# A Mamba and mixture-of-experts kernel: the first half of dt is copied out of its PSUM bank once, and Relu and Abs are made from the copy

## The edit

The first half leaves the bank by one activation, Identity with the bias, into tmpB; `act_dt` is raised after it. In `softplus` of that half Relu goes from tmpB to tmpA, Abs is made in place in tmpB, and a new semaphore, `act_abs`, orders Exp behind Abs. The second half is as before.

```diff
-        act_dbc, act_dt = sem("act_dbc"), sem("act_dt")
+        act_dbc, act_dt, act_abs = sem("act_dbc"), sem("act_dt"), sem("act_abs")
...
                 t = M if v == 0 and h else F
-                e.activation(tmpA[:, h, :], t[:, :], ACT.Relu, bias=dt_bias(v % 2, h))
-                e.activation(tmpB[:, h, :], t[:, :], ACT.Abs, bias=dt_bias(v % 2, h)).then_inc(act_dt, 1)
+                if h:
+                    e.activation(tmpA[:, h, :], t[:, :], ACT.Relu, bias=dt_bias(v % 2, h))
+                    e.activation(tmpB[:, h, :], t[:, :], ACT.Abs, bias=dt_bias(v % 2, h)).then_inc(act_dt, 1)
+                else:
+                    e.activation(tmpB[:, h, :], t[:, :], ACT.Identity, bias=dt_bias(v % 2, h)).then_inc(act_dt, 1)
 
             def softplus(v, h):
                 e.wait_ge(act_dt, 2 * v + h + 1)
+                if h == 0:
+                    e.activation(tmpA[:, h, :], tmpB[:, h, :], ACT.Relu)
+                    e.activation(tmpB[:, h, :], tmpB[:, h, :], ACT.Abs).then_inc(act_abs, 1)
+                    e.wait_ge(act_abs, v + 1)
                 e.activation(tmpB[:, h, :], tmpB[:, h, :], ACT.Exp, scale=-1.0).then_inc(act_exp, 1)
```

## What the kernel has to compute

```python
def mamba(x, in_w, conv_w, conv_b, x_w, dt_w, dt_b, A_log, Dp, out_w):
    xz = x @ in_w.T
    xi, z = jnp.split(xz, 2, axis=-1)            # 256 features each
    xi = silu(causal_conv4(xi, conv_w) + conv_b)
    dt, Bm, Cm = jnp.split(xi @ x_w.T, [8, 8 + 16], axis=-1)
    delta = jax.nn.softplus(dt @ dt_w.T + dt_b)
    A = -jnp.exp(A_log)
    # h_t = h_(t-1) * exp(delta_t A) + (delta_t xi_t) B_t ;  y_t = h_t . C_t
    y = scan(...) + xi * Dp
    return (y * silu(z)) @ out_w.T
# out = x + xn + combine(mamba_f(ln(xn)), mamba_b(ln(xn) reversed)) + experts(xn)
```

## Baseline

| | |
|---|---|
| time, median of 3 runs | 967.52 us (966.24 to 972.04) |
| profiled execution: its own time, span | 972.05 us, 970.3 us |
| VectorE (DVE) busy | 880.2 us, 91% |
| TensorE (PE) busy | 833.9 us, 86% |
| GpSimd (POOL) busy | 806.4 us, 83% |
| ScalarE (ACT) busy | 700.7 us, 72% |

### Profiler output for the unedited kernel

One profiled execution on the slowest core, in us unless ns is written; L12 is line 12 of the kernel. 1 busy time (PEld: TensorE's weight loads), 2 busy tenths in 40 slices (PEclk: granted clock), 3 DMA queues, 4 the chain that ended last, 5 costly groups with the idle time before them and its releaser, 6 DMA issues.

```text
span 970.3 us, 10705 instructions
## 1 busy us (share of the span) xinstructions
PE 833.9 (86%) x3003; PEld 335.4 (35%) x3003; DVE 880.2 (91%) x621; ACT 700.7 (72%) x1171; POOL 806.4 (83%) x454
## 2 busy tenths in 40 slices
PE   8788877886588988999898999989899899699577
PEld 5234322231133533444243444435343342124122
DVE  4899789998798899999799898998989899987987
ACT  4897864746458889887979789798887868374640
POOL 0479666999999989998698888988888899999993
PEclk9878889888798999999899998999999898888898
DMA  6667242343174537364463546555363434624300
GB/s 201 197 194 187 82 130 56 134 119 109 68 182 133 138 105 213 93 180 116 157 159 96 164 119 195 136 160 134 99 173 108 148 90 138 148 82 138 88 0 12
DMA packets 91309, 125.57 MB, mean 129 GB/s; under 512 B 8041, under 2 KB 62698, under 8 KB 87154
## 3 DMA queue, kind: packets, MB, share of 16 engines
q1 hardware_dynamic: 88464, 120.15, 44.2%
q0 software_dynamic: 2048, 4.20, 1.3%
q10 hardware_dynamic: 738, 0.53, 0.2%
HBM read 77.53 MB, written 14.29 MB: 95 GB/s over the span
## 4 chain that ended last, share of the span: by engine, by line
PE 27%; issue 14%; ACT 9%; POOL 8%; DVE 2%; ACTq 0%; POOLq 0%
PE y L580 9%; POOL hs L1300 5%; PE front L518 4%; PE in_b L556 3%; ACT L899 3%; ACT dA L890 2%; PE moe L721 2%; DVE hs L1087 2%; PE front L549 1%; PE front L626 1%; PE front L531 1%; PE moe L674 1%; POOL gu_w L1290 1%; PE moe L679 1%; PE front L592 1%
## 5 line engine op out<-in xcount | busy, mean ns | idle before, releaser
L1300 POOL TENSOR_TENSOR hs<-hs,C_rep 128x1024 f32<-128x1024 f32 x253 | 591.9, 2357 | 76.5 <-DVE hs L1087 42.1
L1068 DVE TENSOR_TENSOR in_b<-in_b,B_rep 128x1024 f32<-128x1024 f32 x256 | 300.6, 1219 | 57.0 <-PE in_b L556 53.6
L890 ACT ACTIVATE dA<-delta_rep,A_sb 128x511 f32<-128x511 f32 x512 | 333.7, 715 | 16.5 <-DVE hs L1087 8.9
L580 PE MATMUL y<-hs,cst 128*32 128x512 f32 x1024 | 280.0, 670 | 27.7 <-POOL hs L1300 15.9
L1087 DVE TENSOR_TENSOR_SCAN hs<-dA,in_b 128x1024 f32<-128x1024 f32 x128 | 285.3, 2269 | 6.3 <-PE y L580 6.3
L1085 DVE TENSOR_TENSOR_SCAN hs<-dA,in_b 128x1024 f32<-128x1024 f32 x128 | 285.2, 2268 | 4.2 <-PE y L580 4.2
L556 PE MATMUL in_b<-du,cst 128*128 128x512 f32 x256 | 146.4, 655 | 31.4 <-DVE hs L1087 22.9
L580 PEld LDWEIGHTS y<-hs,cst 128*32 128x32 f32 x1024 | 53.3, 117 | 207.8 <-issue 165.0
L518 PE MATMUL front<-xpad,w_in 128*128 128x512 f32 x248 | 121.2, 612 | 3.6 <-ACT xpad L809 1.9
L899 ACT ACT_TABLE_LOAD x71 | 91.1, 1283 | 17.9 <-PE moe L721 7.9
L556 PEld LDWEIGHTS in_b<-du,cst 128*128 128x128 f32 x256 | 45.1, 203 | 92.6 <-issue 91.5
(11 more groups left out here) (138 smaller groups left out, 811.7 us busy)
## 6 DMA issues: line engine op xcount, KB each, us to landing
delta_rep<-tmpA SPq DMA_DIRECT2D x126, 256.0 KB, 4.4
B_rep<-dbc_scratch SPq DMA_DIRECT2D x16, 1024.0 KB, 5.2
C_rep<-dbc_scratch SPq DMA_DIRECT2D x16, 1024.0 KB, 7.9
gu_w<-in_gate_up SPq DMA_DIRECT2D x39, 384.0 KB, 3.4
dn_w<-in_down SPq DMA_DIRECT2D x39, 192.0 KB, 2.6
xs<-sorted_tokens SPq DMA_DIRECT2D x39, 64.0 KB, 3.5
sorted_ffn<-ys SPq DMA_DIRECT2D x39, 64.0 KB, 2.1
sorted_tokens<-up_f SPq DMA_DIRECT2D x9, 256.0 KB, 4.7
```

Source lines behind the costliest of these rows:

```text
L580: i = e.matmul(Y[c * DD:(c + 1) * DD, :], sel, hs[:, (m + 2 * w + rh) % NH, r * L:(r + 1) * L], start=False, stop=(rh == 1 and r == RH - 1 ...
L890: i = e.activation(dA[:, m // 2 % NA, r * L + 1:(r + 1) * L], src, ACT.Exp, scale=A_sb[:, d, 2 * p + jj, r:r + 1])
L1068: e.tensor_tensor(to, in_b[:, 2 + 2 * odd, :].unsqueeze(1).broadcast_to([P, RH, L]), by, ALU.mult).then_inc(dve_mult, 1)
L1300: e.tensor_tensor(hs[:, m % NH, :], hs[:, m % NH, :], C_rep[:, u % 2, RH * rh:RH * rh + RH, :].rearrange("p r t -> p (r t)"), ALU.mult).th ...
```

## A guess before measuring

The stage was taken to run between TensorE and ScalarE, mattering only through the in_b products. Terms -4, +4.6 and +0.6 us gave about +1 us on 967.5 us: 968.5 us, 8 times in 10 between 961 and 977 us.

## Timing with the edit

Change in run time: -0.45%.

The changed kernel takes 964.27 us (median of 17 runs, 962.6 to 969.0) against 968.57 us (17 runs, 966.24 to 973.46). The ratio is 0.9955 (95% interval 0.994 to 0.997): 0.45% faster, where 0.1% slower was forecast. The profiled execution has a span of 966.2 us.

What follows compares the result with a forecast made beforehand.

Steps and rivals of the forecast that it cites:

- the longer softplus: Softplus of the first half: one more ScalarE pass adds 0.57 us per unit, +4.6 us over about eight units.
- the sooner release: Front bank of the dt stage: TensorE's second product starts 0.67 us sooner, -4 us over about six TensorE-bound units.
- about eight units with ScalarE last: Dt stage: in about eight units ScalarE ends last, so sooner release is worth nothing and 0.57 us is added, +4.6 us.
- The price of one unit: ScalarE's work per unit: Relu and Abs from SBUF, 1.24 us, less one bank read, 0.67 us, adds 0.57 us.
- the chain of waits of one middle unit: One middle unit: Exp at 417.88, second half's Abs until 420.23, z product at 420.27, so ScalarE ends last.
- How many units TensorE bounds: Dt stage: about six units taken as TensorE-bound, each gaining 0.67 us from the sooner release, -4 us.
- The 0.6 us at the start: Kernel start: the first dt goes straight into the first scan, so the longer softplus adds 0.6 us.
- The strongest way to the other side: ScalarE last in all 16 units, z copies and decays delayed: 18 us more, 986 us; slower by over 1%, chance 0.14.

## Looking back

### Why the prediction was wrong: the longer softplus, charged at 4.6 us, cost next to nothing beside the sooner release

The forecast was about 1 us slower, 968.5 us; measured was 4.3 us faster, 964.3 against 968.6 us (ratio 0.9955, interval 0.994 to 0.997). The time lay inside the stated range of 961 to 977 us and within 1%, but on the other side.

- **The main cause is the sooner release of the bank.** TensorE's dt product of the second half waits for ScalarE to read the first half out of the one front bank; with one read in place of two it can start 0.57 us sooner. With the sooner release alone, and no added pass on ScalarE, the kernel took 964.0 us, as with the whole change. With the added pass alone and the release as late as before it took 971.6 us. No run separates the release from ScalarE's decays and copies behind it, which come sooner as well, but in the kernel before VectorE had no wait for the decays. The forecast had -4 us for this term (six units at 0.67 us); the release alone measured -4.7 us. The size was right, in part by luck: in the traces the units did not gain 0.6 us each but moved by up to 5 us both ways.
- **The step that failed is the cost of the longer softplus, +4.6 us from "about eight units with ScalarE last".** With and without the added pass, at the sooner release, the kernel took 964.3 and 964.0 us. The added pass shows as 0.66 to 0.71 us between VectorE's scans in three units, those where TensorE's z product waited for the second half's Abs with and without it. The other units of the two traces differ by up to 2.1 us both ways, and not by a steady 0.6 us. The price of one unit was about right; the count was not. It was an extrapolation from the chain of waits of one middle unit, in which ScalarE's softplus and the second half's Abs really ended last. In the kernel before, the z product waited for that Abs in 2 of 15 units, 1.8 us in all, and in the changed kernel in 4, 8.0 us. With the release as late as before, the added pass cost between nothing and 5 us (ratio 1.0024, interval 0.9993 to 1.0055), so what it costs by itself stays open.
- **How many units TensorE bounds was about right.** The forecast gave TensorE six. A zero product of 512 columns, put behind the second dt product in each of fifteen units, cost 18.8 us, and the traces show its cost, 0.8 to 3.6 us, in eight of them. The same product put into the wait, where TensorE idles, cost 3 us.
- **The 0.6 us at the start is not shown.** The first dt was to go straight to the first scan. The first scan did begin 0.73 us later (34.73 against 34.00 us), but it began as late, at 34.72 us, with the sooner release alone, which adds no pass. VectorE's product ahead of that scan waited 3.2 us before and 3.8 us after for a transfer, and not for softplus.
- **TensorE's clock was left out, and single units move with it by more than the release did.** In one unit TensorE idled 1.43 us before the second dt product and then worked at the lower clock (granted 0.50), that product in 2.07 us; after the change it idled 0.86 us, the granted clock was 1.00 and the product took 1.12 us. That unit's six steps fell from 22.90 to 21.08 us, three times the 0.57 us. But with the added pass alone TensorE idled the same 1.43 us in that unit, the product took 1.12 us, and the six steps 21.63 us; so the shorter wait is not shown to be what kept the clock up. Over the whole kernel a higher clock did not pay by itself: with the wait filled by a zero product the median granted clock rose from 0.915 to 0.9215, as with the change (0.922), and the time was 971.7 us, not under 968.6, though in four units that product outlasted the wait. How the 4.3 us divide between the sooner start and the clock is not settled. The kernel with the sooner release alone was about 3 us faster than the kernel before when runs at the same clock, 0.917, are put side by side (963.3 to 965.1 against 966.6 to 967.2 us), so the clock is not all of it.
- **The strongest way to the other side did not come.** ScalarE last in all units, 986 us, had no support in the two waits of the z product.

### What to carry to other kernels

Where one engine's wait for another is to be shortened by work put elsewhere, count in the list of waits how often the other engine is really last at the next join; the chain of one stretch shows a case, not its share. An engine that idles in front of a stage can still be the one that bounds it: a dummy operation put ahead of the wait and one put behind it tell the two apart, here 3 against 18.8 us, and the traces then show in which units. Reading a shared bank once and making the rest from the copy was worth a further pass on an engine that has room, here 0.45%. A single unit of one trace proves little where TensorE's clock changes: put the same unit of several kernels side by side, one for each part of the change.

### What the runs showed of the hardware that was not expected

- Two activations of ScalarE that read PSUM and add a bias column followed each other by 0.57 us (411.58 to 412.15 us before), two that read SBUF without one by 0.52 us (416.31 to 416.83 us after), and one that waits for its forerunner's result by 0.64 us (416.83 to 417.47). The change so adds 0.52 + 0.64 - 0.57 = 0.59 us of ScalarE's time per unit, beside 0.57 us forecast from the durations. The rows do not put the difference down to PSUM: copies out of it without a bias (zs, 128x512) took 0.585 us each, less than the 0.62 us of Relu and Abs from SBUF.
- The length of TensorE's wait did not by itself set the clock behind it. In one unit the second dt product took 2.07 us after 1.43 us of idle time in the kernel before, and 1.12 us after the same 1.43 us in the kernel with the added pass alone. In another it took 1.12 us after 3.83 us in the kernel before, and 2.07 us after only 3.25 us in the changed one.
- A zero product of 256 columns took 0.70 us at the upper clock and 1.22 us at the lower. Put behind the second dt product it took 0.70 us in only three of fifteen units, and the kernel lost 10 us by the ratio (1.0103, interval 1.0061 to 1.0145) at a median clock of 0.904.
